# A batch's preparation spread over four slots, with q made two batches ahead and the normalising activations placed behind the copy of the turned maxima

**Trace summary.** One profiled execution on the slowest core, in us unless ns is written; L12 is line 12 of the kernel. 1 busy time (PEld: TensorE's weight loads), 2 busy tenths in 40 slices (PEclk: granted clock), 3 DMA queues, 4 the chain that ended last, 5 costly groups with the idle time before them and its releaser, 6 DMA issues.

```text
span 504.4 us, 9354 instructions
## 1 busy us (share of the span) xinstructions
PE 422.4 (84%) x2827; PEld 206.7 (41%) x2827; DVE 400.5 (79%) x1623; ACT 316.4 (63%) x620; POOL 208.0 (41%) x387
## 2 busy tenths in 40 slices
PE   4458888989998899899899989997999977899663
PEld 3233433444544445443444444454454532333221
DVE  6968786786877778877877787786898777897997
ACT  1004675687859677966878596687778542441971
POOL 3140742373247246533823563373244210000795
PEclk9956998998999999999999999999999998999998
DMA  8760360036005403600450171036000110110122
GB/s 265 204 161 1 105 147 3 0 126 147 1 33 142 101 0 106 148 23 1 145 129 0 65 169 43 0 126 146 1 3 23 44 42 0 23 41 21 42 63 83
DMA packets 28433, 36.84 MB, mean 73 GB/s; under 512 B 2144, under 2 KB 24224, under 8 KB 26912
## 3 DMA queue, kind: packets, MB, share of 16 engines
q1 hardware_dynamic: 27312, 34.68, 25.3%
q10 hardware_dynamic: 1072, 1.57, 1.2%
HBM read 19.41 MB, written 16.78 MB: 72 GB/s over the span
## 4 chain that ended last, share of the span: by engine, by line
PE 49%; DVE 23%; ACT 10%; issue 8%; DMA 3%; POOL 3%; POOLq 2%; DVEq 1%; SPq 0%; ACTq 0%
PE PVB L498 12%; PE ROWB L473 9%; PE CHB L486 7%; PE MB L530 6%; ACT YS L747 5%; PE MB L540 3%; DVE JUNK L943 3%; PE ROWB L633 3%; DMA YS<-parts_scratch 3%; PE MB L506 2%; DVE YS L1236 2%; PE CHB L633 2%; ACT XN L718 2%; DVE CHB L1236 2%; DVE ST L913 2%
## 5 line engine op out<-in xcount | busy, mean ns | idle before, releaser
L943 DVE CUSTOM_DVE_ANT_0 JUNK<-ROWB,TRI 128x384 bf16<-128x384 f32 (+3 forms) x512 | 221.0, 486 | 54.8 <-PE ROWB L473 54.0
L747 ACT ACTIVATE YS<-CHB 128x512 f32<-128x512 f32 x320 | 170.5, 611 | 60.6 <-PE CHB L486 60.6
L859 POOL TENSOR_SCALAR_AFFINE_SELECT YS<-YS 128x256 f32<-128x256 f32 x256 | 103.8, 413 | 173.6 <-ACT YS L747 165.9
L473 PE MATMUL ROWB<-YS 96*128 96x384 bf16 (+3 forms) x512 | 116.6, 310 | 11.4 <-issue 7.0
L486 PE MATMUL CHB<-YS 104*128 104x384 bf16 (+3 forms) x512 | 114.1, 302 | 9.0 <-ACT YS L747 6.3
L498 PE MATMUL PVB<-YS,VP 128*32 128x512 f32 (+3 forms) x1024 | 96.2, 450 | 10.0 <-POOL YS L859 10.0
L473 PEld LDWEIGHTS ROWB<-YS 96*128 96x128 bf16 x512 | 42.6, 99 | 86.3 <-issue 40.4
L486 PEld LDWEIGHTS CHB<-YS 104*128 104x128 bf16 x512 | 42.9, 98 | 45.4 <-ACT YS L747 24.1
L498 PEld LDWEIGHTS PVB<-YS,VP 128*32 128x32 f32 x1024 | 35.2, 110 | 37.8 <-POOL YS L859 24.7
L701 ACT ACTIVATE YS<-MB 8x1024 bf16<-8x1024 bf16 x32 | 32.5, 1016 | 24.1 <-PE MB L519 23.9
L943 DVE DVE_READ_ACCUMULATOR2_ANT MX<- 128x1 f32 x512 | 42.4, 83 | 0.0
(11 more groups left out here) (132 smaller groups left out, 506.9 us busy)
## 6 DMA issues: line engine op xcount, KB each, us to landing
YS<-parts_scratch SPq DMA_DIRECT2D x28, 384.0 KB, 7.3
parts_scratch<-PARTS SPq DMA_DIRECT2D x15, 384.0 KB, 2.5
parts_scratch<-PARTS SPq DMA_DIRECT2D x15, 256.0 KB, 2.2
X<-in_x SPq DMA_DIRECT2D x8, 256.0 KB, 5.5
xn_scratch<-XN2S SPq DMA_DIRECT2D x8, 256.0 KB, 2.1
XS<-xn_scratch SPq DMA_DIRECT2D x8, 256.0 KB, 2.6
out<-X SPq DMA_DIRECT2D x8, 256.0 KB, 2.3
parts_scratch<-PARTS SPq DMA_DIRECT2D x15, 128.0 KB, 1.8
```

What stands on the lines that cost most here:

```text
L473: last = pe.matmul(ROWP[BANK[u]][:, col:col + keys], QP[par][0:ROWS_K, pair, P * qb:keys], KZ[par][i % 2][0:ROWS_K, pair, 0:keys], start=T ...
L747: act.activation(PT[s % 2][:, c, :], CH[BANK[c]], ACT.Exp).then_inc(exp_done, 1)
L859: pool.affine_select(out=v, in_=v, pattern=[[0, 2], [1, P]], compare_op=ALU.is_ge, fill=0.0, base=0, channel_multiplier=-1).then_inc(causa ...
L943: last = dve.tensor_tensor_reduce(out=JUNK[BANK[u]][:, col:col + n], in0=ROWP[BANK[u]][:, col:col + n], in1=TRI[:, T - n:T], scale=1.0, sc ...
```

**Starting point.**

| | us |
|---|---|
| median of 3 runs | 508.92 |
| their range | 505.30 to 509.52 |
| profiled execution | 506.12 |
| its span, first to last instruction | 504.4 |
| TensorE's mean granted clock | 0.963 |

**Task.**

```python
x = x + attn(layernorm(x), W_attn, W_proj)     # x: (8, 512, 128)
#   qkv = x @ W_attn; q, k rotated (rope); att = softmax(q k^T / sqrt(8), causal); (att @ v) @ W_proj
x = x + ffn(layernorm(x), gate_w, experts)
#   gates = sinkhorn(clip(x @ gate_w), 8 iterations); top 64 tokens per expert, those with gate > 0.5
```

**Patch.**

`EXTRAS` and the other tables now name the batch by an offset, and q (xnT, q, qs, the normalising of x) is prepared two batches ahead, in slot 3; k, ks stay one batch ahead, in slot 0, and v in slot 1. The logits move from slot 3's x2 to its x0. Both rotations and q's two subtracts are in slot 0 and k's subtracts in slot 1; all cuts are on ScalarE (the last q part was on VectorE). The parts are stored first q, then k. The normalising of x stands behind `v1` of slot 3, that is behind the copy of the turned maxima, where it stood behind `w9` of slot 0, before it. The second layernorm moves likewise from `w9` to `v1` of slot 2, its statistics and deviations from c3 and x3 to x3 and x4 of slot 1. In every slot `u5` moves behind `c0` and `x1`. Batch 0 keeps the old places (tables `FIRST_...`) but for its last q cut, which ScalarE makes behind `c7` of slot 1, and it gets the slot 3 work for batch 2 besides. The rest of the diff passes batch numbers in place of `Batch` objects and counts the bank's turns from one table.

```diff
-        ("v", 3), ("u", 3), ("mx", 0), ("v", 1), ("v", 2), ("u", 4), ("u", 5), ("c", 0), ("x", 1),
+        ("v", 3), ("u", 3), ("mx", 0), ("v", 1), ("v", 2), ("u", 4), ("c", 0), ("x", 1), ("u", 5),
...
-EXTRAS = {(0, 1): "xnT n", (0, 2): "q n", (0, 3): "qs n", (0, 4): "k n", (1, 0): "ks n",
-          (1, 1): "yT p", (1, 2): "proj p", (1, 3): "v n", (2, 4): "xn2T p", (3, 2): "logits p"}
-
-
-
-ROTATE = {(0, "c", 4): 0, (1, "u", 2): 1}
-CUT = {(1, "x", 0): (0, 0), (1, "v", 1): (1, 0), (1, "c", 1): (1, 1), (1, "u", 6): (0, 1),
-       (1, "x", 3): (1, 2)}
-CUT_V = {(1, "c", 4): (0, 2)}
-PART_ORDER = [(0, 0), (1, 0), (1, 1), (0, 1), (1, 2), (0, 2)]
-SUBTRACT = {(1, "u", 2): (1, 0), (1, "u", 3): (0, 0), (1, "c", 1): (0, 1), (1, "u", 6): (1, 1)}
-NORMALIZE = (0, "w", 9)
-
-STATISTICS2 = (1, "c", 3)
-RSTD2_AT = (1, "x", 3)
-NORMALIZE2 = (2, "w", 9)
+
+
+
+EXTRAS = {(0, 1): ("k", 1), (0, 2): ("ks", 1), (1, 1): ("yT", -1), (1, 2): ("proj", -1), (1, 3): ("v", 1),
+          (2, 4): ("xn2T", -1), (3, 0): ("logits", -1), (3, 2): ("xnT", 2), (3, 3): ("q", 2), (3, 4): ("qs", 2)}
+ROTATE = {(0, "w", 9): (0, 1), (0, "c", 4): (1, 1)}
+CUT = {(0, "v", 1): (0, 0, 1), (0, "c", 1): (0, 1, 1), (0, "x", 3): (0, 2, 1),
+       (1, "x", 0): (1, 0, 1), (1, "v", 1): (1, 1, 1), (1, "c", 1): (1, 2, 1)}
+SUBTRACT = {(0, "u", 2): (0, 0, 1), (0, "c", 1): (0, 1, 1), (1, "u", 2): (1, 0, 1), (1, "u", 3): (1, 1, 1)}
+NORMALIZE = {(3, "v", 1): (2,)}
+PART_ORDER = [(0, 0), (0, 1), (0, 2), (1, 0), (1, 1), (1, 2)]
+
+FIRST_EXTRAS = {(0, 1): ("xnT", 1), (0, 2): ("q", 1), (0, 3): ("qs", 1), (0, 4): ("k", 1), (1, 0): ("ks", 1), (1, 3): ("v", 1)}
+FIRST_ROTATE = {(0, "c", 4): (0, 1), (1, "u", 2): (1, 1)}
+FIRST_CUT = {(1, "x", 0): (0, 0, 1), (1, "v", 1): (1, 0, 1), (1, "c", 1): (1, 1, 1), (1, "u", 6): (0, 1, 1),
+             (1, "x", 3): (1, 2, 1), (1, "c", 7): (0, 2, 1)}
+FIRST_SUBTRACT = {(1, "u", 2): (1, 0, 1), (1, "u", 3): (0, 0, 1), (1, "c", 1): (0, 1, 1), (1, "u", 6): (1, 1, 1)}
+FIRST_NORMALIZE = {(0, "w", 9): (1,)}
+FIRST_ORDER = [(0, 0), (1, 0), (1, 1), (0, 1), (1, 2), (0, 2)]
+
+STATISTICS2 = (1, "x", 3)
+RSTD2_AT = (1, "x", 4)
+NORMALIZE2 = (2, "v", 1)
+
+
+def planned(steps, first):
+
+    def of(b):
+        entries = steps if b > 0 else {**{at: v for at, v in steps.items() if v[-1] == 2}, **first}
+        return {at: v[:-1] + (b + v[-1],) for at, v in entries.items() if 0 <= b + v[-1] < B}
+    return [of(b) for b in range(B)]
...
-            def cut(b, w, i):
-
-                dve.wait_ge(resid[w], 3 * b + i + 1)
-                if i == 0:
-                    dve.wait_ge(stored[w], 48 * b)
-                dve.tensor_copy(PARTS[w][:, i, :], RES[w][:, :]).then_inc(part[w], 1)
```

More of the change, by code:

```diff
@@ L84, with _shared_bank_users @@
 ZEROED = {0: 2, 1: 6, 3: 6, 2: 8}
[L87 to L105, removed]
+def _shared_bank_users():
+    users = [("xnT", 0)]
+    for b in range(B):
+        for s in range(4):
+            for kind, i in STEP:
+                if kind == "x" and (s, i) in EXTRAS_OF[b]:
+                    users.append(EXTRAS_OF[b][s, i])
+                elif kind == "mx":
+                    users.append(("mx", 4 * b + s))
+                elif kind == "ot" and s % 2 == 0 and (s > 0 or b > 0):
+                    users.append(("ot", 4 * b + s - 1))
+    users += [("ot", 4 * B - 1)] + [(name, B - 1) for name in ("yT", "proj", "xn2T", "logits")]
+    return {user: n for n, user in enumerate(users)}
+BANK_TURN = _shared_bank_users()
 DIRECT = 5
@@ L137, with __init__ @@
 class Batch:
[L140 to L160, removed]
+    def __init__(self, b):
+        self.b, self.par, self.prev, self.nxt = b, b % 2, b > 0, b < B - 1
 def build(nc, x_in, w_qkv, w_swap, w_proj, gate_w, experts, rope, tri, ident, small, out):
@@ L357, in batches @@
             for b in range(B):
-                one(Batch(b, b % 2, prev=b > 0, nxt=b < B - 1))
+                one(Batch(b))
         def store_part(queue, b, par, w, n):
@@ L436, in _ @@
             load_xn2(1)
-            save_xn2(Batch(B, 0, order=MISC_END))
+            save_xn2(B - 1)
             for b in range(2, B):
@@ L564, in _ @@
             warm_up(18)
-            start = Batch(-1, 1, order=MISC_START)
-            xn_transposed(start)
+            xn_transposed(0)
             pe.wait_ge(weights, 48)
@@ L647, in _ @@
                 if kind == "w":
-                    chunk(B - 1, 1, 3, i, end)
+                    chunk(B - 1, 1, 3, i)
                 elif kind == "v":
@@ L653, in _ @@
             experts_next(1)
-            out_transposed(end, B - 1, 3, "ot3")
+            out_transposed(B - 1, 3)
             column_sums(0, 3)
-            y_transposed(end)
+            y_transposed(B - 1)
             experts_next(1)
-            proj(end)
+            proj(B - 1)
             column_sums(0, 4)
@@ L662, in _ @@
             experts_next(2)
-            xn2_transposed(end)
-            logits(end)
+            xn2_transposed(B - 1)
+            logits(B - 1)
             for i in range(SINKHORN_ITERS):
@@ L757, in _ @@
             extras = {"xnT": xn_taken, "v": v_taken, "yT": y_taken, "xn2T": xn2_taken}
-            start = Batch(-1, 1, order=MISC_START)
-            xn_taken(start)
+            xn_taken(0)
             act.wait_ge(built, 8)
@@ L802, in _ @@
             values_taken(B - 1, 3)
-            y_taken(end)
+            y_taken(B - 1)
             for n in range(DENSE_END - 1):
@@ L806, in _ @@
             normalize_x2(B - 1)
-            xn2_taken(end)
+            xn2_taken(B - 1)
             for n in range(DENSE_END - 1, STORED):
```

197 lines of the change are left out of this document (99 added, 98 removed).

**Outcome.** The edit saved 2.8% of the run time.

| us | before | after |
|---|---|---|
| median | 507.68 (4 runs) | 493.70 (4 runs) |
| range | 505.30 to 509.52 | 493.01 to 494.83 |
| span of the profiled execution | 504.4 | 492.6 |

The median of before is of four runs here, one more than was shown above. The ratio is 0.972, its 95% interval 0.968 to 0.976. So the change brings 14 us, 2.8%. The first view of the kernel after is the windows by batch: batch 0, batches 1 to 5, batch 6, batch 7 to its last copy of the maxima, the rest; it answers the earlier trace rows. Columns as there: length, busy us by engine, clock, DMA share, GB/s.

The account below looks back on a forecast made before the run. No engine is full, so order and waits bound the kernel. Saved: 11.5 in batches 1 to 5, plus 4.4, less 3.2 and 0.2, is 12.5: 493.6 profiled from 506.12, median 496 with 2.8 added; range 488 to 504.

Parts of the forecast that it names:

- The split into work and stalls: Batch 4: 40.4 us of work from bare slots of 8.1 plus TensorE inserts, and 4.7 of stalls, together 45.1.
- The fill's wait at the third value group: Slot 1: TensorE's 1.5 us wait for a causal fill goes; 0.8 comes before the last value group, in interval 2.
- Batch 0 was mis-sized: Batch 0: +3.2 us, from 2.15 of added xnT, q and qs and row loads starting 1.05 later.
- Batch 7 was mis-sized: Batch 7: +0.2 us; interval 1 falls from 10.88 to 9.5, interval 2 gains 1.6 of stalls, logits' 0.8 off the tail.
- the credit for the 0.6 in interval 3: Slot 3 of a steady batch: the 0.6 us stall goes since the normalising stands behind the copy.
- slot 2's stalls: Interval 2: 0.8 us for the late last value group and 1.0 for late exponentials, on 9.8 of work.
- so it is hidden at 0: u5 behind c0 in every slot: gains 0, since c0 waits for the copy; 0.22 us a slot if the copy were late.
- A: Rival, steady batches: late exponentials and fills are absorbed, a batch takes 41.5 us, 22.8 saved, 486; chance 0.12.
- B: Rival, steady batches: half the first exponentials' delays, 2.2 us, is paid; a batch takes 44.6, 4.2 saved, 505; chance 0.13.
- C: Rival, all four slots: first exponentials' delays pass wholly to slot ends; a batch takes 46.2 us, 5.4 lost, 514; chance 0.07.
- D: Rival, slot 1's fill wait stays, 1.5 us at the last value group; batch 43.9, 500.5; chance 0.68 together with the forecast.
- 0.7 at most: q2 cut moved from VectorE to ScalarE: one of seven casts is 0.74 us longer, so at most 0.7 gained; counted 0.

Follow-up runs that it names:

- the best kernel: Changed kernel with x's normalising in single activations behind w9 of each slot, batch 0's last q cut on VectorE, second layernorm later: 479.2 us, ratio 0.944.
- the fourth corner: Changed kernel with statistics and deviations back at c3 and x3 of slot 1 and both normalisings ahead of the copy: 484.0 us, ratio 0.953.
- everything but the spreading: Kernel before with u5 behind c0, statistics and deviations at x3 and x4 of slot 1, both normalisings behind v1: 515.9 us, ratio 1.015.
- the spreading alone: Changed kernel with u5 back before c0, statistics and deviations back at c3 and x3, both normalisings ahead of the copy: 488.0 us, ratio 0.960.

**Why the prediction was right, and where it was off.**

**The split into work and stalls held.** Bare slots of 8.1 and the inserts gave 40.4, and the best kernel runs at 40.65; a bare slot is 8.11 in the changed kernel. The forecast of the intervals, 10.4, 10.3, 11.6 and 10.9, reads 10.3 to 10.6, 10.0, 11.4 and 11.2 in the trace, and the first exponentials stand 2.71 and 3.21 behind the copy where 2.65 and 3.15 were worked out. The fill's wait at the third value group is gone, and 0.6 stands ahead of the last one where 0.8 was forecast. The row loads of batch 4 start 4.2 behind slot 1's copy, 6 sooner than the 10.2 of before, where 3.5 was forecast, and the waits for rows are gone (3.0 in batches 2 to 5 before, so a good part of what the steady batches saved; no run puts the old order of the parts back alone). Of the 0.8 of stall in batch 4's slot 2, which the prediction gave to VectorE, 0.35 was such a wait.

**The total was in part luck.** Between the profiled executions 11.8 were saved for a forecast of 12.5, the sum of errors that cancel: steady batches 12.5 for 11.5 and batch 6 5.0 for 4.4 on one side, batch 0 4.8 for 3.2 and batch 7 1.4 for 0.2 on the other, and 0.5 ahead of batch 0 that no term had. The profiled execution took 494.29 for 493.6; the median came out at 493.7 for 496 since it lies 0.6 below the profiled one here and lay 2.8 above it before.

**Batch 0 was mis-sized**: +4.8 for +3.2. The kernel before with only the deviations moved has the same batch 0 as the kernel before, since the second layernorm has nothing to do there. Its intervals are 13.6, 12.3, 9.79 and 9.06, together 44.7; in the one execution of before that I had read they were 12.3, 10.8, 12.5 and 9.8, together 45.4. So the first two intervals vary by 2.8 with the same code (granted clock 0.78 and 0.86, against 0.89 and 1.00), and all of it comes back: TensorE waits 1.33 for the rows and not 3.23, and the clock doesn't fall behind that wait. Interval 1 is 12.2 to 12.3 in the traces of all eleven experiments. The two intervals and the row wait of that kernel:

```profile
70.21:80.00 9.79, 8.34 (x79) 4.05 (x75) 8.01 (x38) 6.72 (x12) 3.25 (x8) 1.00 0.67 140
80.00:89.06 9.06, 8.84 (x84) 3.82 (x76) 7.96 (x37) 7.66 (x15) 3.27 (x8) 1.00 0.01 3
...
77.94 0.38 PE L473 MATMUL ROWB<-YS 96*128 96x512 bf16 x1 [1.33 <-issue]
```

The changed kernel's 13.5, 12.3, 13.27 and 11.16 are 5.5 above this. The added work is 2.1 of it, as forecast (2.15). The other 3.5 are interval 2: the rows are waited for 2.3 longer (3.64), and the clock behind the wait is 0.50 where it was 1.00. The term that was too small is the late row loads, 1.05 by a cut placed later: they start 12.2 behind slot 1's copy and not 10.4, 1.8 later, of which the cut is 1.0 by the experiment with it on VectorE. The rest has no experiment; v's projection, which fell into a slow stretch in the changed kernel, took 2.02 and not 1.43.

**Batch 7 was mis-sized** by 1.2: its intervals gave +1.4 where 1.0 was forecast, and the 0.8 of logits that was taken off the tail didn't come back there (114.9 and 114.8 behind the last copy).

**The step that failed is the credit for the 0.6 in interval 3**: "The 0.6 of interval 3 goes, since the normalising stands behind the copy." The 0.6 goes with the normalising in either place. With the spreading, slot 3's TensorE work is 1.4 longer, ScalarE idles 1.64 ahead of the copy, and the normalising is free there: 10.07 with it ahead, 11.16 behind. I charged 0.3 for the activations behind the copy and 0.3 for the round trip from q to qs; the activations cost 1.1, and of the round trip no stall shows, since the interval with the normalising ahead is 10.07 for 10.25 of work. In the same way slot 2's stalls, forecast at 1.8, were real (11.4 for 9.8 of work) but came from the placement and not from the spreading; the last kernel runs that slot in 9.46, the logits' 0.8 moved out of it, and the fourth corner in 9.91 with them.

**The step "so it is hidden at 0" for u5 failed** too, on the good side: it brings 2 to 4 us. The copy ends at 1.04 and c0 starts at 1.20 behind the copy's start, as I had it, but that says the reverse of what I read from it. TensorE comes to c0 after the copy is done, so there is no wait for u5 to hide in: with u5 ahead c0 starts at 1.42, and the first exponential and k's projection come 0.22 later. That is the 0.22 a slot that I had kept for a late copy.

**The rivals.** A (486, the delays absorbed) did not happen: slots 2 and 3 paid for them. That the fourth corner has nearly its time, 484, is another mechanism, exponentials that aren't late. B, C and D did not happen. C's mechanism, a late first exponential that passes wholly to the slot's end, held in slot 3 for two thirds (1.1 of 1.6). D's wait before the last value group is there, but 0.6 long and not 1.5.

**The two rules.** On casts on VectorE beside GpSimd's work (the Trainium skill, SBUF — State Buffer, Who interferes with whom: whoever comes first holds the shared ports, and the other waits): I took the one cast of 1.37 in seven for an exception, and it was a matter of place. In the kernel before with only the deviations moved all seven take 1.36, and in everything but the spreading too:

```profile
L924 DVE CAST PARTS<-RES x7: 1359/1365/1366, 63.9 to 335.6; 128x512 bf16<-128x512 f32 x7
...
243.91 2.27 POOL L847 TENSOR_TENSOR RES<-RES,PARTS 128x512 f32<-128x512 f32 x2 [0.38 <-ACT PARTS L741]
245.11 1.37 DVE L924 CAST PARTS<-RES 128x512 bf16<-128x512 f32 x1 [0.42 <-POOL RES L847]
```

There the cast starts with the second of the two subtracts. In the kernel before the statistics stand ahead of it, and the six short casts start when only 0.35 of that subtract is left:

```profile
200.83 1.16 POOL L847 TENSOR_TENSOR RES<-RES,PARTS 128x512 f32<-128x512 f32 x1
201.64 0.62 DVE L924 CAST PARTS<-RES 128x512 bf16<-128x512 f32 x1
```

So the traces agree with the rule for a cast that meets a whole subtract, and the "0.7 at most" of the prediction was read from one order of the work only. What moving the steady batches' cut to ScalarE brings is not shown: no run puts it back in the changed kernel. On the clock (the Trainium skill, TensorE: Matmul & The Clock Gate, Part 1: idleness halves it): a fall after a wait shows again at 79 to 83 us, but the added work did not fall into the slow stretch, as the rows had it; interval 3 of batch 0 is 11.16, the same as in a steady batch.

**Left open**: why interval 0 takes 10.28 in some batches and 10.63 in others of the same execution, why batch 0's first two intervals run at a lower clock in some executions, 0.8 of its late row loads, and 1.5 us of the early deviations' price in timed runs.

**What to carry to other kernels.**

When one engine's inserts are spread over the slots, every other engine's idle time moves with them: place the small work again afterwards, ahead of the handover where its engine now waits, instead of keeping a place that was right for the old order. Two placements that feed each other (here the deviations and the normalising) have to be tried together; put back one at a time they gave 9.3 and 0, both put back made the kernel 9.7 faster. A kernel's floor can be estimated from its emptiest slots (40.4 of 45.1 here, and 40.65 was reached), and it says when to stop. And an instruction is hidden in a wait only if the engine comes to that wait before it ends: compare the two times.

**What the runs showed of the hardware.**

A stall can be paid twice. TensorE's granted clock fell from 1.00 to 0.50 for some 3 us shortly after a wait, and this is not the same in every batch: in the kernel with only the normalisings moved it fell in batches 1 to 4 and in 6, but not in 5, whose waits are the same (1.0 for xnT, then 1.5 for a fill and, some 4 us on, 1.1 for an exponential, behind which the clock fell); interval 2 was 11.8 with it and 10.6 without. One such stretch of that kernel, in windows of 1 us:

```profile
267.00:268.00 1.00, 1.00 (x5) 0.83 (x6) 0.00 (x0) 1.00 (x3) 0.41 (x1) 0.50 0.84 213
268.00:269.00 1.00, 1.00 (x7) 0.71 (x6) 0.44 (x2) 0.49 (x2) 0.82 (x2) 0.50 0.23 57
```

The traces of the changed kernel, of the spreading alone, and of the fastest one have no such stretch in batches 1 to 6; the kernel before has one, in batch 1. So by an estimate from these rows, the 1.5 of the wait and the 1.2 between 11.8 and 10.6, removing that wait could be worth up to 2.7 in a batch where the clock would have fallen. No run removes it alone.

A cast on VectorE that starts together with a GpSimd subtract took 1.36 in place of 0.63, in all 14 cases of the two kernels with later statistics and no spreading. The batch 0 of one and the same code took its first two intervals in 23.1 us in one kernel's trace and in 25.9 in another's, so a term that is read from a single execution can be off by that much: 2.8, where the whole change is worth 14.
